# Embedding copies of 128 rows with their thirds on every third partition, and a product of 64 rows in quarters

## The chip, the core and the metric

The kernel runs on one core of one Trainium2 chip. The metric is the device time of one execution in microseconds (us). The core has a matmul engine (PE, TensorE; its weight loads are shown as PEld), DVE (VectorE), ACT (ScalarE), POOL (GpSimd) and SP (SyncE, which here only issues DMAs), and 16 DMA engines that move data between device memory and on-chip memory.

## The reference

The model looks up 39 embeddings of 32 numbers for each of 2048 samples, lets them interact in two layers, and feeds sums of the results through three dense layers:

```
e = stack(tbl_f[ids[:, f]] for f in range(39))              # (2048, 39, 32)
conv1 = einsum('bid,bjd,ijk->bkd', e, e, W1)                # 39 x 39 pairs -> 128
hidden1, final1 = conv1[:, :64], conv1[:, 64:]
conv2 = einsum('bid,bjd,ijk->bkd', e, hidden1, W2)          # 39 x 64 pairs -> 128
z = sum over d of concat(final1, conv2)
y = relu(relu(concat(z, dense) @ W_top1 + b1) @ W_top2 + b2) @ W_top3
```

All is computed in float32.

## The kernel before

**Tiles and chunks.** The 2048 samples are 16 tiles of 128, each cut into two chunks. A chunk holds 64 samples by 32 numbers, 2048 columns, in four slices of 512.

**hidden1** is the part that the change touches. The 780 unordered pairs of features (a feature with itself among them) are multiplied on DVE and summed over pairs on PE. For that a tile's embeddings are written to device memory (`xt`, one 8 KB row per feature and chunk: the spills, `xt<-emb`, with the first rows once more behind the last, `xt<-xt`), and five *copies* of them are loaded to on-chip memory by SP (`copies<-xt`). Copy 0 to 3 hold 117 rows, three thirds of 39; third g goes to partitions g, g+3, g+6 and so on, and holds the features rotated by `ROTATION[u][g]`. A product of two copies multiplies 117 pairs at once. `PRODUCTS` lists seven: product 0 is copies 0 and 4, product 1 is 0 and 1, then 0 and 2, 1 and 2, 0 and 3, 1 and 3, 2 and 3. Six products of 117 are 702 pairs; product 0 has the 78 that are left, in two thirds of copy 4, whose last third is zero.

Each product is taken in two *banks* of two slices. DVE (`multiply`, L757; in the last two chunks both slices at once, L752) writes the elementwise products of two slices to a ring of four slots (`blocks`); PE (`hidden_step`, L424) multiplies each with the weights `w_pairs`, slice c into columns 64c to 64c+63. The semaphore `multiplied` counts what DVE has finished, `hid_pairs` what PE has consumed. DVE runs three products ahead of PE.

**Loads.** `load_copy` issues one DMA for each third: 14 per chunk, 39 rows each. Copies 0 to 3 have two buffers, copy 4 has one. A buffer is loaded again when its last product of the chunk that held it is multiplied (`sp.wait_ge(multiplied, ...)`); the order on SP is copy 0, 4, 1, 2, 3, with the spills of the next tile in between and, at a tile's start, a wait for its spill.

**Other work.** PE also sums the second layer (`gram_group` L449, `final_sums` L466 and L471) and the dense layers; ACT sorts and copies their results; DVE transposes a tile's lookups (L733, once per tile) and the hidden sums (L779, twice per chunk); POOL gathers the lookups of 23 large tables row by row (L390). The 16 small tables are looked up by matmuls ahead of the first chunk, until some 148 us.

Of the kernel before, what the change touches and what calls it, by code (L numbers as in the profile page):

```python
# [30 lines left out]
THIRDS = 3  # L31
ROWS = THIRDS * F
PRODUCTS = [(0, 4), (0, 1), (0, 2), (1, 2), (0, 3), (1, 3), (2, 3)]
STEPS = len(PRODUCTS)
LAST = STEPS - 1
# [40 lines left out]
                                     for u, v in PRODUCTS if v < 4 for g in range(THIRDS)}  # L76
ROTATION.append((0, LEFT))
COPIES = len(ROTATION)

AGAIN = max(r for rs in ROTATION for r in rs)  # L80
XROWS = F + AGAIN


BANKS = 2
PAIR = [(0, 2), (1, 3)]
RING = 4
# [9 lines left out]
def since(count, first):  # L96
    return count >= first
# [6 lines left out]
def build(nc, dense, ids, hot_ids, hot_rows, stack_c, tables, pairs, finals, layers, xt, hot_t, hot_kept_rows, y_out):  # L104
    with ExitStack() as ctx:
# [10 lines left out]
        copies = sb("copies", [P, 2 * COPIES - 1, COLS], F32)  # L116
        x_copy = [[copies[0:ROWS, 4 * s + u if u < 4 else 8, :] for s in range(2 if u < 4 else 1)] for u in range(COPIES)]
        blocks = sb("blocks", [P, 2 * RING, SLICE], F32)
# [24 lines left out]

        w_mirrored = xdiag[:, :, :].rearrange("p a b -> p (a b)")[0:ROWS, 0:STEPS * (HID + HALF_HID)].rearrange("p (t k) -> p t k", t=STEPS)
        hot_table = [weights[0:HOT_P, n % TABLES * PART_WORDS:n % TABLES * PART_WORDS + 3 * HOT_C[n] * D].rearrange("p (c s d) -> p s c d", c=HOT_C[n], s=3)
# [75 lines left out]
        N_GROUPS = len(GROUPS)  # L221
        PAIRS_A_CHUNK = STEPS * BANKS
        PAIRS_A_TILE = 2 * PAIRS_A_CHUNK
# [3 lines left out]
        AT_ONCE = 12  # L227

        def pairs_done(chunk, t, bank):

            return PAIRS_A_CHUNK * chunk + BANKS * t + bank + 1

# [21 lines left out]
        def loads_done(u, tile, k):  # L254

            return 16 * len(ROTATION[u]) * (tile + 1 if len(x_copy[u]) == 2 else 2 * tile + k + 1)

        @block.sync
        def _(sp):
            sp.dma_start(ids_tile[0][:, :], ids_t[0]).then_inc(ids_loaded[0], 16)  # L260
            sp.dma_start(hot_in, hot_ids.rearrange("n b -> (n b)").rearrange("(p t) -> p t", p=P)).then_inc(hot_in_loaded, 16)
            sp.dma_start(w_pairs[0:ROWS, :, :], pairs[0]).then_inc(w1_loaded, 16)
            sp.dma_start(w_mirrored, pairs[1]).then_inc(w1_loaded, 16)
# [79 lines left out]

# [71 lines left out]
        def _(pe):  # L415

            def hidden_step(k, chunk, t):
                if t == 0 and since(chunk, 2):
                    pe.wait_ge(hid_turned, 2 * chunk - 2)
                for bank in range(BANKS):  # L420
                    pe.wait_ge(multiplied, pairs_done(chunk, t, bank))
                    for c in range(2):
                        at = 2 * ((PAIRS_A_CHUNK * k + BANKS * t + bank) % RING) + c
                        mm = nc.tensor.matmul(hidden[64 * c:64 * c + 64, k % 2, bank, :],  # L424
                                              w_pairs[0:ROWS, t, bank * HALF_HID:bank * HALF_HID + HID],
                                              blocks[0:ROWS, at, :], start=(t == 0), stop=(t == LAST))
                    mm.then_inc(hid_pairs, 1)
# [149 lines left out]
        def _(act):  # L577
# [132 lines left out]
            copy_rows(LOOKUPS - 1)  # L710
            act.wait_ge(cleared, 3)
            pair_body(0, True)
# [11 lines left out]
        def _(dve):  # L724
# [11 lines left out]
            def two_slices(tile, bank):  # L736
                return tile[:, :].rearrange("p (c b n) -> p c b n", c=2, b=BANKS)[:, :, bank, :]

            def multiply(p, k, t):
                chunk = 4 * p + k  # L740
                u, v = PRODUCTS[t]
                for w in (u, v):
                    if COPY_USES[w][0] == t:
                        dve.wait_ge(copied[w][k % len(x_copy[w])], loads_done(w, 2 * p + k // 2, k % 2))
                for bank in range(BANKS):
                    n = PAIRS_A_CHUNK * k + BANKS * t + bank
# [3 lines left out]
                    a, b = x_copy[u][k % len(x_copy[u])], x_copy[v][k % len(x_copy[v])]  # L750
                    if chunk >= CHUNKS - 2:
                        op = nc.vector.tensor_tensor(blocks[0:ROWS, at:at + 2, :], two_slices(a, bank),  # L752
                                                     two_slices(b, bank), ALU.mult)
                    else:
                        for c, q in enumerate(PAIR[bank]):
                            cols = slice(q * SLICE, (q + 1) * SLICE)
                            op = nc.vector.tensor_tensor(blocks[0:ROWS, at + c, :], a[:, cols], b[:, cols], ALU.mult)  # L757
                    op.then_inc(multiplied, 1)
# [42 lines left out]
            nc.vector.tensor_tensor(w_pairs[0:ROWS, :, :], w_pairs[0:ROWS, :, :], w_mirrored, ALU.add).then_inc(w_ready, 1)  # L801
            dve.wait_ge(w_ready, 1)
# [19 lines left out]

            dve.wait_ge(cleared, 3)
            dve.wait_ge(hot_consts_loaded, 32)
# [54 lines left out]
def layouts(W1, W2, W_top1, b_top1, W_top2, b_top2, W_top3, dense):  # L879
# [12 lines left out]
    W2 = W2.reshape(F, HID, CONV2)[ORDER].reshape(F * HID, CONV2)  # L892
    pairs = np.zeros((2, ROWS, STEPS, HID + HALF_HID), "float32")
    for t, (u, v) in enumerate(PRODUCTS):
        for g in range(min(len(ROTATION[u]), len(ROTATION[v]))):
            for i in range(F):
                a, b = (i + ROTATION[u][g]) % F, (i + ROTATION[v][g]) % F
                for side, row in enumerate([w1[a, b], w1[b, a]][0:1 if a == b else 2]):
                    pairs[side, THIRDS * i + g, t, 0:HID] = row[0:HID]
                    pairs[side, THIRDS * i + g, t, HID:] = row[0:HALF_HID]  # L900

# [48 lines left out]
```

## Time and profile before

| | |
|---|---|
| median of 3 runs | 873.08 us (869.61 to 877.34) |
| the profiled execution | 869.84 us, its span 867.7 us |
| granted TensorE clock, mean | 0.99 |
| PE busy | 820.2 us, 95% |
| DVE busy | 771.3 us, 89% |
| ACT busy | 601.3 us, 69% |
| POOL busy | 442.9 us, 51% |
| loads of copies | 448 DMAs of 312 KB |

Busy times are sums over the whole span; the first 148 us are lookups of the small tables and have other limits than the tiles behind them. The DMA share that the profile gives is a mean over the 16 engines.

### The profile page before, as it was taken

What the parts mean: (1) busy time and instruction counts of PE and PEld (TensorE: products, weight loads), DVE (VectorE), ACT (ScalarE), POOL (GpSimd) and SP (SyncE); (2) the same over time, 40 slices, a digit from 0 to 9 for tenths busy, and PEclk for the clock granted to TensorE, in tenths of its full rate; (3) what the DMA queues carried; (4) which work ended last, traced back from release to release, by engine and by line L of the source; (5) the groups of instructions that cost most, each with busy time, mean ns of one, the idle gap of its engine ahead of it and who ended that gap; (6) DMA issues with size and microseconds to landing.
All of it is one profiled execution on the core that took longest, in us unless ns stands there. A gap on an engine that the chain in (4) does not pass through costs nothing.

```text
span 867.7 us, 17074 instructions
## 1 busy us (share of the span) xinstructions
PE 820.2 (95%) x6232; PEld 487.7 (56%) x6232; DVE 771.3 (89%) x1340; ACT 601.3 (69%) x1587; POOL 442.9 (51%) x388
## 2 busy tenths in 40 slices
PE   1999889887999999999999999999999999999996
PEld 0566555222746565656565656565656474756566
DVE  5999899996899999999999999999999999999951
ACT  1333323286587878787878787878787878787873
POOL 5788840754355656565656564656565656400000
PEclk9999999998899999999999999999999999999999
DMA  5366677798888889888888898989898889886200
GB/s 130 132 149 149 190 214 231 181 257 246 253 241 278 245 252 256 255 246 249 258 234 260 239 278 241 255 233 250 221 256 231 248 238 267 245 272 205 94 2 1
DMA packets 143111, 188.29 MB, mean 217 GB/s; under 512 B 112362, under 2 KB 120762, under 8 KB 125044
## 3 DMA queue, kind: packets, MB, share of 16 engines
q1 hardware_dynamic: 128228, 178.40, 70.1%
q0 software_dynamic: 12288, 6.32, 5.3%
q10 hardware_dynamic: 2512, 2.49, 0.9%
q8 instruction: 49, 0.80, 0.4%
q14 instruction: 34, 0.28, 0.1%
HBM read 172.92 MB, written 19.21 MB: 221 GB/s over the span
## 4 chain that ended last, share of the span: by engine, by line
PE 61%; DVE 28%; DMA 4%; issue 3%; ACT 2%; SPq 1%; DVEq 0%; ACTq 0%
PE hidden L424 29%; DVE blocks L757 16%; PE sums L449 9%; PE sums L466 8%; PE hidden L515 4%; PE sums L491 3%; DVE arena L820 3%; DVE copies L820 3%; DVE turned L820 3%; DMA copies<-xt 3%; PE sums L471 3%; PE sums L481 2%; PE sums L483 2%; DVE turned L779 1%; ACT arena L614 1%
## 5 line engine op out<-in xcount | busy, mean ns | idle before, releaser
L390 POOL DMA_INDIRECT emb<-in_tbl,ids_tile x384 | 442.7, 1153 | 311.0 <-PE hidden L424 211.3
L757 DVE TENSOR_TENSOR blocks<-copies 117x512 f32<-117x512 f32 x840 | 519.5, 687 | 49.2 <-PE hidden L424 37.5
L424 PE MATMUL hidden<-blocks,w_pairs 117*64 117x512 f32 x1792 | 426.5, 604 | 13.3 <-DVE blocks L757 9.5
L614 ACT ACTIVATE arena<-sums 64x480 f32<-64x480 f32 (+2 forms) x936 | 293.0, 313 | 131.3 <-PE sums L449 116.6
L424 PEld LDWEIGHTS hidden<-blocks,w_pairs 117*64 117x64 f32 x1792 | 150.9, 137 | 213.2 <-issue 88.2
L449 PEld LDWEIGHTS sums<-xdiag,turned 64*103 64x103 f32 x2000 | 99.2, 168 | 77.1 <-issue 30.1
L602 ACT ACTIVATE xdiag<-turned 32x468 f32<-32x468 f32 (+1 forms) x256 | 118.8, 464 | 4.0 <-DVE turned L733 0.9
L449 PE MATMUL sums<-xdiag,turned 64*103 64x78 f32 x2000 | 113.2, 258 | 0.5
L585 ACT ACTIVATE hid_high<-hidden 32x512 f32<-32x512 f32 x128 | 75.3, 588 | 11.8 <-PE hidden L424 9.8
L466 PE MATMUL sums<-arena,weights 128*128 128x128 f32 x640 | 80.9, 283 | 0.5 <-ACT arena L614 0.5
L466 PEld LDWEIGHTS sums<-arena,weights 128*128 128x128 f32 x640 | 75.0, 194 | 3.0 <-ACT arena L614 0.6
L515 PE MATMUL hidden<-arena,weights 125*96 125x512 bf16 (+1 forms) x208 | 46.8, 380 | 18.7 <-DVE arena L820 18.5
L684 ACT ACTIVATE act<-hidden 96x896 bf16<-96x896 f32 x16 | 14.6, 912 | 51.4 <-PE hidden L515 51.4
L515 PE MATMUL hidden<-turned,weights 125*96 125x384 bf16 (+1 forms) x212 | 45.5, 371 | 4.0 <-DVE turned L820 4.0
L820 DVE TENSOR_SCALAR arena<-blocks,row_number 125x1024 bf16<-125x1024 int16 (+1 forms) x104 | 41.1, 469 | 7.4 <-DMA blocks<-hot_t 5.6
L684 ACT ACTIVATE hid_high<-hidden 96x1024 bf16<-96x1024 f32 x16 | 16.3, 1019 | 41.8 <-PE hidden L515 41.8
L820 DVE TENSOR_SCALAR turned<-blocks,row_number 125x896 bf16<-125x896 int16 (+1 forms) x106 | 41.0, 459 | 4.7 <-PE hidden L515 4.6
L515 PEld LDWEIGHTS hidden<-arena,weights 125*96 125x96 bf16 x208 | 25.4, 127 | 35.1 <-issue 19.4
L733 DVE STREAM_TRANSPOSE turned<-emb 128x1248 f32<-128x1248 f32 x16 | 39.4, 2463 | 0.0
L591 ACT ACTIVATE hidden<-hidden 32x512 f32<-32x512 f32 x64 | 36.2, 566 | 1.4
L515 PEld LDWEIGHTS hidden<-turned,weights 125*96 125x96 bf16 x212 | 25.9, 127 | 18.9 <-issue 5.1
L752 DVE TENSOR_TENSOR blocks<-copies 117x1024 f32<-117x1024 f32 x28 | 32.4, 1217 | 4.5 <-PE hidden L424 4.5
(49 smaller groups left out, 462.3 us busy)
## 6 DMA issues: line engine op xcount, KB each, us to landing
copies<-xt SPq DMA_DIRECT2D x448, 312.0 KB
blocks<-hot_t SPq DMA_DIRECT2D x16, 500.0 KB
emb<-in_tbl,ids_tile POOLq DMA_INDIRECT x384
xt<-emb SPq DMA_DIRECT2D x32, 152.0 KB, 12.0
xt<-xt SPq DMA_DIRECT2D x16, 304.0 KB
hot_kept_rows<-rows SPq DMA_DIRECT2D x8, 480.0 KB, 10.3
emb<-hot_kept_rows SPq DMA_DIRECT2D x15, 256.0 KB, 5.8
xt<-emb SPq DMA_DIRECT2D x32, 104.0 KB
```

The lines of the kernel that those rows point to most:

```text
L390: pool.indirect_dma_start(out=emb[u][:, f * D:(f + 1) * D], out_offset=None, in_=tables[f], in_offset=bass.IndirectOffsetOnAxis(ap=ids_til ...
L424: mm = nc.tensor.matmul(hidden[64 * c:64 * c + 64, k % 2, bank, :], w_pairs[0:ROWS, t, bank * HALF_HID:bank * HALF_HID + HID], blocks[0:RO ...
L449: mm = nc.tensor.matmul(into[0:GS, half, r * GM:(r + 1) * GM], gst[k // 2][rows, 2 * place + k % 2, :], xdiag[rows, place, :], start=True, ...
L466: mm = nc.tensor.matmul(fin_conv2, w_fin2[:, n, :], gram2[:, n, cols], start=(n == 0), stop=(n == FH - 1))
L515: mm = nc.tensor.matmul(hidden[0:3 * D, j % 2, bank, skip:512], upper[n][:, c, :], hot_ones[j][:, c, bank * 512 + skip:(bank + 1) * 512], ...
L585: op = nc.scalar.activation(hid_high[32 * q:32 * q + 32, :], hidden[32 * other:32 * other + 32, k % 2, bank, :], ACT.Copy)
L591: op = nc.scalar.activation(hidden[rows, k % 2, 0, :], hidden[rows, k % 2, 1, :], ACT.Copy)
L602: op = nc.scalar.activation(xdiag[rows, places, q % 2 * F:(q % 2 + 1) * F], gst[k // 2][rows, 2 * places.start + k % 2:2 * places.stop:2, ...
L614: op = nc.scalar.activation(out[:, :, cols].rearrange("p h (u b) -> p h u b", u=2), g[rows, i], ACT.Copy)
L733: nc.vector.transpose(gst[u][:, :, HID:GS].rearrange("p r f -> p f r"), emb[u][:, :].rearrange("p (f d) -> p f d", d=D)).then_inc(xt_ready, 1)
L757: op = nc.vector.tensor_tensor(blocks[0:ROWS, at + c, :], a[:, cols], b[:, cols], ALU.mult)
L820: nc.vector.tensor_scalar(hot_ones[j][:, c, skip:], hot_index[n][:, h * HALF_B + skip:(h + 1) * HALF_B], row_number[0:HOT_P, at + c:at + c ...
```

## The change

The four main copies get 128 rows: 117 as before and, in the last 11 partitions, the features 0 to 10 (copies 0 and 1) or 11 to 21 (copies 2 and 3). Products 1 and 6 thereby also hold 22 pairs of a feature with itself. 56 of the 78 pairs of product 0 are left, and copy 4 carries them in partitions 64 to 127: in runs of 17, 18, 18 and 11 rows. Product 0 multiplies these 64 rows of copies 0 and 4 alone. DVE does so with two instructions of 64 rows and 1024 columns; the first writes partitions 0 to 63 of one ring slot, the second partitions 64 to 127. PE takes the four slices as four matmuls of 64 rows by 64 columns, one in each quarter of its array. A chunk has 13 ring slots for 14. Each copy is loaded with four DMAs, 20 per chunk. Copy 4 is not cleared any more, and the pair weights have 128 rows.

```diff
-ROTATION.append((0, LEFT))
+EXTRA = P - THIRDS * F
+TAIL = THIRDS * F
+EXTRAS = [0, 0, EXTRA, EXTRA]
+MIDDLE = HALF_ROWS // THIRDS
+RUNS = [[(slice(g, TAIL, THIRDS), r, F) for g, r in enumerate(rs)] + [(slice(TAIL, P), EXTRAS[u], EXTRA)] for u, rs in enumerate(ROTATION)]
+RUNS.append([(slice(THIRDS * (MIDDLE + 1), TAIL, THIRDS), MIDDLE + 1 + LEFT, F - MIDDLE - 1),
+             (slice(HALF_ROWS, TAIL, THIRDS), MIDDLE - LEFT, F - MIDDLE), (slice(HALF_ROWS + 1, TAIL, THIRDS), MIDDLE, F - MIDDLE),
+             (slice(TAIL, P), LEFT, EXTRA)])
...
-        PAIRS_A_CHUNK = STEPS * BANKS
+        PAIRS_A_CHUNK = 1 + LAST * BANKS
...
-                elif v == 4:
-                    sp.wait_ge(cleared, 3)
-                elif chunk == 1:
+                elif chunk == 1 and v < 4:
                     sp.wait_ge(hot_looked, COPIES_FREE)
-                for g, r in enumerate(ROTATION[v]):
-                    sp.dma_start(x_copy[v][k % ahead][g::THIRDS, :],
-                                 xt[u, r:r + F, k, :]).then_inc(copied[v][k % ahead], 16)
+                for at, r, n in RUNS[v]:
+                    sp.dma_start(x_copy[v][k % ahead][at, :], xt[u, r:r + n, k, :]).then_inc(copied[v][k % ahead], 16)
...
+                if t == 0:
+                    pe.wait_ge(multiplied, pairs_done(chunk, 0, 0))
+                    for bank in range(BANKS):
+                        rows = slice(HALF_ROWS * bank, HALF_ROWS * (bank + 1))
+                        for c in range(2):
+                            at = 2 * (PAIRS_A_CHUNK * k % RING) + c
+                            mm = nc.tensor.matmul(hidden[64 * c:64 * c + 64, k % 2, bank, :],
+                                                  w_pairs[rows, 0, bank * HALF_HID:bank * HALF_HID + HID],
+                                                  blocks[rows, at, :], start=True, stop=False)
+                    mm.then_inc(hid_pairs, 1)
+                    return
...
+                if t == 0:
+                    n = PAIRS_A_CHUNK * k
+                    if since(chunk, 1):
+                        dve.wait_ge(hid_pairs, pairs_done(chunk, 0, 0) - RING)
+                    at = 2 * (n % RING)
+                    for bank in range(BANKS):
+                        op = nc.vector.tensor_tensor(blocks[HALF_ROWS * bank:HALF_ROWS * (bank + 1), at:at + 2, :],
+                                                     two_slices(a[HALF_ROWS:, :], bank), two_slices(b[HALF_ROWS:, :], bank), ALU.mult)
+                    op.then_inc(multiplied, 1)
+                    return
...
-            nc.vector.memset(x_copy[4][0], 0.0).then_inc(cleared, 1)
```

`HALF_ROWS` is 64, `MIDDLE` 21, `LEFT` 16. All other accesses to copies, blocks and pair weights go from 117 rows to 128.

On SP, the start of a tile's loads (copy 0, copy 4, then copy 1) stood before the change as

```order
L341 DMA copies<-xt 39x2048 [waits multiplied,spilled1]
L341 DMA copies<-xt 39x2048 x2
L341 DMA copies<-xt 39x2048 [waits multiplied]
L341 DMA copies<-xt 39x2048
L341 DMA copies<-xt 39x2048 [waits multiplied]
```

and stands now as

```order
L351 DMA copies<-xt 39x2048 [waits multiplied,spilled1]
L351 DMA copies<-xt 39x2048 x2
L351 DMA copies<-xt 11x2048
L351 DMA copies<-xt 17x2048 [waits multiplied]
L351 DMA copies<-xt 18x2048 x2
L351 DMA copies<-xt 11x2048
L351 DMA copies<-xt 39x2048 [waits multiplied]
```

Copy 0 goes from three transfers to four, copy 4 from two to four, under the same waits; nothing changes its place.

On DVE, the first product of a chunk, behind the transpose of a tile's lookups (`copied4_0` counts the landed loads of copy 4), stood before as

```order
L733 STREAM_TRANSPOSE turned<-emb 128x39x32 [waits hot_rows_loaded1,gathered1_2,gram_filled,gathered1_1,gathered1_0]
L757 TENSOR_TENSOR blocks<-copies 117x512 [waits hid_pairs,copied4_0,copied0_0]
L757 TENSOR_TENSOR blocks<-copies 117x512
L757 TENSOR_TENSOR blocks<-copies 117x512 [waits hid_pairs]
L757 TENSOR_TENSOR blocks<-copies 117x512
L757 TENSOR_TENSOR blocks<-copies 117x512 [waits hid_pairs,copied1_0]
```

and stands now (for a neighbouring tile) as

```order
L753 STREAM_TRANSPOSE turned<-emb 128x39x32 [waits hot_rows_loaded0,gathered0_2,gram_filled,gathered0_1,gathered0_0]
L772 TENSOR_TENSOR blocks<-copies 64x1024 [waits hid_pairs,copied4_0,copied0_0]
L772 TENSOR_TENSOR blocks<-copies 64x1024
L786 TENSOR_TENSOR blocks<-copies 128x512 [waits hid_pairs,copied1_0]
L786 TENSOR_TENSOR blocks<-copies 128x512
```

Four instructions became two of twice the width, with one wait for PE where there were two.

## Rows read from the trace of the kernel before

**Rows 1.** The page's slices of the span: 40 equal slices, tenths busy.

```profile
PE   1999889887999999999999999999999999999996
...
DMA  5366677798888889888888898989898889886200
```

**Rows 2.** Timeline of DVE: start us, length us; first and eleventh of eleven transposes.

```profile
273.85 2.47 DVE L733 STREAM_TRANSPOSE turned<-emb 128x1248 f32<-128x1248 f32 x1
...
704.41 2.46 DVE L733 STREAM_TRANSPOSE turned<-emb 128x1248 f32<-128x1248 f32 x1
```

**Rows 3.** Stretches: busy us (and instructions) of each engine, clock, DMA share, GB/s.

```profile
core 0: us, PE busy (x) PEld busy (x) DVE busy (x) ACT busy (x) POOL busy (x), PEclk, DMA share, GB/s
273.85:704.41 430.56, 428.19 (x3402) 259.22 (x3402) 401.30 (x652) 350.31 (x951) 252.62 (x230) 1.00 0.88 248
```

**Rows 4.** DMA queues from 770 to 790 us: packets, MB, share of 16 engines.

```profile
DMA packets 833, 5.14 MB, mean 257 GB/s; under 512 B 207, under 2 KB 207, under 8 KB 207
...
q1 hardware_dynamic: 830, 5.10, 82.5%
...
copies<-xt SPq DMA_DIRECT2D x16, 312.0 KB
```

**Rows 5.** DMA queues from 24.0 to 25.4 us: one transfer of 125 rows (`blocks<-hot_t`, 500 KB).

```profile
DMA packets 46, 0.19 MB, mean 135 GB/s; under 512 B 0, under 2 KB 0, under 8 KB 46
...
q1 hardware_dynamic: 46, 0.19, 32.7%
```

**Rows 6.** DMA queues from 103 to 104 us, 125 and 39 rows queued together.

```profile
q1 hardware_dynamic: 51, 0.29, 82.1%
...
blocks<-hot_t SPq DMA_DIRECT2D x1, 500.0 KB
...
copies<-xt SPq DMA_DIRECT2D x1, 312.0 KB
```

**Rows 7.** DMA queues from 797.8 to 798.6 us, behind a pause.

```profile
DMA packets 43, 0.28 MB, mean 348 GB/s; under 512 B 9, under 2 KB 9, under 8 KB 9
...
q1 hardware_dynamic: 43, 0.28, 85.3%
```

**Rows 8.** Waits of the whole span: us in total, times, longest us.

```profile
DVE blocks L757 <- DMA copies<-xt: 6.7, 5, 3.5
```

**Rows 9.** Timelines of PE and DVE: banks of `hidden_step`, and multiplications.

```profile
510.21 3.65 PE L424 MATMUL hidden<-blocks,w_pairs 117*64 117x512 f32 x16
...
506.86 9.79 DVE L757 TENSOR_TENSOR blocks<-copies 117x512 f32<-117x512 f32 x16
```

**Rows 10.** Tile `copies`: ns min/median/max of one, first and last start us.

```profile
L757 DVE TENSOR_TENSOR blocks<-copies x840: 641/683/734, 142.2 to 789.7; 117x512 f32<-117x512 f32 x168
L341 SPq DMA_DIRECT2D copies<-xt x448: 720/729/8202, 100.8 to 803.2; - x150
...
L752 DVE TENSOR_TENSOR blocks<-copies x28: 1181/1219/1227, 793.0 to 831.5; 117x1024 f32<-117x1024 f32 x28
```

**Rows 11.** Timeline of DVE at the start; in brackets the idle time before.

```profile
5.04 1.76 DVE L799 MEMSET copies<- 117x2048 f32 x1 [0.37 <-issue]
8.26 0.86 DVE L801 TENSOR_TENSOR w_pairs<-w_pairs,xdiag 117x672 f32<-117x672 f32 x1 [1.46 <-DMA xdiag<-in_pairs]
```

**Rows 12.** Timeline of SP: issues of one tile that are not copies.

```profile
504.67 1.82 SPq L313 DMA_DIRECT2D xt<-emb  x2
...
507.27 0.36 SPq L287 DMA_DIRECT2D emb<-hot_kept_rows  x1
...
529.98 3.89 SPq L313 DMA_DIRECT2D xt<-emb  x2
...
541.23 1.34 SPq L313 DMA_DIRECT2D xt<-emb  x2
```

**Rows 13.** Stretch from 809 to 811 us, columns as in rows 3.

```profile
809.00:811.00 2.00, 2.00 (x22) 1.92 (x20) 2.00 (x3) 1.67 (x4) 0.00 (x0) 1.00 0.51 160
```

**Rows 14.** Stretch from 200 to 244 us, columns as in rows 3.

```profile
200.00:244.00 44.00, 38.37 (x256) 20.58 (x254) 31.84 (x51) 28.48 (x75) 18.82 (x19) 0.84 0.89 259
```

More of the change, by code:

```diff
@@ L31 @@
 THIRDS = 3
-ROWS = THIRDS * F
+HALF_ROWS = P // 2
 PRODUCTS = [(0, 4), (0, 1), (0, 2), (1, 2), (0, 3), (1, 3), (2, 3)]
@@ L76 @@
                                      for u, v in PRODUCTS if v < 4 for g in range(THIRDS)}
-ROTATION.append((0, LEFT))
-COPIES = len(ROTATION)
-AGAIN = max(r for rs in ROTATION for r in rs)
+EXTRA = P - THIRDS * F
[6 more added lines that the diff above has]
+             (slice(TAIL, P), LEFT, EXTRA)])
+COPIES = len(RUNS)
+AGAIN = max(r + n for runs in RUNS for _, r, n in runs) - F
 XROWS = F + AGAIN
@@ L116, in build @@
         copies = sb("copies", [P, 2 * COPIES - 1, COLS], F32)
-        x_copy = [[copies[0:ROWS, 4 * s + u if u < 4 else 8, :] for s in range(2 if u < 4 else 1)] for u in range(COPIES)]
+        x_copy = [[copies[:, 4 * s + u if u < 4 else 8, :] for s in range(2 if u < 4 else 1)] for u in range(COPIES)]
         blocks = sb("blocks", [P, 2 * RING, SLICE], F32)
@@ L227, in build, with pair_of @@
         AT_ONCE = 12
+        def pair_of(t, bank):
+            return 1 + BANKS * (t - 1) + bank if t else 0
         def pairs_done(chunk, t, bank):
-            return PAIRS_A_CHUNK * chunk + BANKS * t + bank + 1
+            return PAIRS_A_CHUNK * chunk + pair_of(t, bank) + 1
         def gram_places(k, chunk, j):
@@ L254, in loads_done @@
         def loads_done(u, tile, k):
-            return 16 * len(ROTATION[u]) * (tile + 1 if len(x_copy[u]) == 2 else 2 * tile + k + 1)
+            return 16 * len(RUNS[u]) * (tile + 1 if len(x_copy[u]) == 2 else 2 * tile + k + 1)
         @block.sync
@@ L261, in _ @@
             sp.dma_start(hot_in, hot_ids.rearrange("n b -> (n b)").rearrange("(p t) -> p t", p=P)).then_inc(hot_in_loaded, 16)
-            sp.dma_start(w_pairs[0:ROWS, :, :], pairs[0]).then_inc(w1_loaded, 16)
+            sp.dma_start(w_pairs[:, :, :], pairs[0]).then_inc(w1_loaded, 16)
             sp.dma_start(w_mirrored, pairs[1]).then_inc(w1_loaded, 16)
@@ L422, in hidden_step @@
                     for c in range(2):
-                        at = 2 * ((PAIRS_A_CHUNK * k + BANKS * t + bank) % RING) + c
+                        at = 2 * ((PAIRS_A_CHUNK * k + pair_of(t, bank)) % RING) + c
                         mm = nc.tensor.matmul(hidden[64 * c:64 * c + 64, k % 2, bank, :],
-                                              w_pairs[0:ROWS, t, bank * HALF_HID:bank * HALF_HID + HID],
-                                              blocks[0:ROWS, at, :], start=(t == 0), stop=(t == LAST))
+                                              w_pairs[:, t, bank * HALF_HID:bank * HALF_HID + HID],
+                                              blocks[:, at, :], start=False, stop=(t == LAST))
                     mm.then_inc(hid_pairs, 1)
@@ L710, in _ @@
             copy_rows(LOOKUPS - 1)
-            act.wait_ge(cleared, 3)
+            act.wait_ge(cleared, 2)
             pair_body(0, True)
@@ L744, in multiply @@
                         dve.wait_ge(copied[w][k % len(x_copy[w])], loads_done(w, 2 * p + k // 2, k % 2))
+                a, b = x_copy[u][k % len(x_copy[u])], x_copy[v][k % len(x_copy[v])]
+                if t == 0:
[8 more added lines that the diff above has]
+                    return
                 for bank in range(BANKS):
-                    n = PAIRS_A_CHUNK * k + BANKS * t + bank
+                    n = PAIRS_A_CHUNK * k + pair_of(t, bank)
                     if since(chunk, 1) or n >= RING:
@@ L756, in multiply @@
                             cols = slice(q * SLICE, (q + 1) * SLICE)
-                            op = nc.vector.tensor_tensor(blocks[0:ROWS, at + c, :], a[:, cols], b[:, cols], ALU.mult)
+                            op = nc.vector.tensor_tensor(blocks[:, at + c, :], a[:, cols], b[:, cols], ALU.mult)
                     op.then_inc(multiplied, 1)
@@ L798, in _ @@
             nc.vector.tensor_copy(hot_narrow, hot_in).then_inc(hot_cast, 1)
[L799 removed]
             dve.wait_ge(w1_loaded, 32)
[L801 removed]
+            nc.vector.tensor_tensor(w_pairs[:, :, :], w_pairs[:, :, :], w_mirrored, ALU.add).then_inc(w_ready, 1)
             dve.wait_ge(w_ready, 1)
@@ L821, in indices_to_ones @@
                                             row_number[0:HOT_P, at + c:at + c + 1], None, ALU.is_equal).then_inc(ones_ready, 1)
-            dve.wait_ge(cleared, 3)
+            dve.wait_ge(cleared, 2)
             dve.wait_ge(hot_consts_loaded, 32)
@@ L892, in layouts, with place @@
     W2 = W2.reshape(F, HID, CONV2)[ORDER].reshape(F * HID, CONV2)
-    pairs = np.zeros((2, ROWS, STEPS, HID + HALF_HID), "float32")
+    pairs = np.zeros((2, P, STEPS, HID + HALF_HID), "float32")
+    def place(row, t, a, b):
+        for side, weight in enumerate([w1[a, b], w1[b, a]][0:1 if a == b else 2]):
+            pairs[side, row, t, 0:HID] = weight[0:HID]
+            pairs[side, row, t, HID:] = weight[0:HALF_HID]
     for t, (u, v) in enumerate(PRODUCTS):
-        for g in range(min(len(ROTATION[u]), len(ROTATION[v]))):
+        for g in range(THIRDS if t else 0):
             for i in range(F):
[L897 to L900, printed above, removed]
+                place(THIRDS * i + g, t, (i + ROTATION[u][g]) % F, (i + ROTATION[v][g]) % F)
+        if t and EXTRAS[u] == EXTRAS[v]:
+            for m in range(EXTRA):
+                place(TAIL + m, t, EXTRAS[u] + m, EXTRAS[v] + m)
+    for m in range(EXTRA):
+        place(TAIL + m, 0, m, m + LEFT)
+    for i in range(MIDDLE + 1, F):
+        place(THIRDS * i, 0, i, (i + LEFT) % F)
+        place(THIRDS * i + 2, 0, i, i)
+    for i in range(EXTRA + LEFT, MIDDLE + 1 + LEFT):
+        place(THIRDS * i + 1, 0, i, i - LEFT)
+    pairs[:, 0:HALF_ROWS, 0] = pairs[:, HALF_ROWS:, 0]
     fin2 = np.zeros((FH, P, CONV2), "float32")
```

6 lines of the change are left out of this document (2 added, 4 removed).

## The prediction

> **What bounds the kernel now.** I read the page's slices first: from about 220 us to 800 us PE is busy nine tenths or more of every slice, and the DMA line stands at 8 to 9 [rows 1]. So the stretch is even, and one period of it can be priced. The transpose of a tile's lookups, one per tile, gives the period: ten tiles from 273.85 to 704.41 us, 43.06 us each [rows 2]. In the same stretch PE is busy 428.19 of 430.56 us (42.8 per tile) and DVE 401.30 (40.1), at a granted TensorE clock of 1.00 [rows 3]. By these rows alone PE is the bound and DVE has 3 us to spare.
>
> The DMA share needs a second look, because it is a mean over 16 engines. Between 770 and 790 us gathers and spills are over and only copies move: 16 transfers of 39 rows are issued, and the share is 82.5%, that is 13.2 engines of 16, for 20 us without a gap [rows 4]. 39 is 13 times 3. Between 24.0 and 25.4 us one transfer of 125 rows runs alone: 32.7%, 5.2 engines; 125 is 5 times 25 [rows 5]. A transfer is thus cut into equal shares, on as many engines as divide its rows, and there is no sixteenth engine with a smaller rest. It is also always the same engines that are taken: with a transfer of 125 rows and one of 39 rows queued together, 82.1% is 13.1 engines, not 13 and 5 side by side [rows 6]. So three engines stand nearly idle while thirteen never rest.
>
> What one 8 KB row costs on its engine: in company 264 us (82.5% of 16 times 20) over 623 packets above 512 B, 0.42 us [rows 4]; just after a pause, when nothing is congested, 10.9 us over 34 packets, 0.32 us [rows 7]. The sum per tile for one of the thirteen: 28 transfers, 3 rows each, 84 rows at 0.42 are 35.3 us. All other transfers: a share of 0.88 of 43.06 us is 37.9 us per engine [rows 3], less the copies' 1092 rows at 0.42 over 16 engines (28.7), leaves 9.2 us. Together 44.5 us in a tile of 43.06: the thirteen are full, and my prices are 3% long, since records of neighbouring rows overlap (13.2 where 13 can work). I take the factor 0.97 along. PE and thirteen DMA engines thus bound the kernel together. DVE waits little for copies, 6.7 us in all [rows 8], since they are loaded about a chunk ahead.
>
> **The change, part by part.**
>
> PE. A product takes two banks of two matmuls; 16 records in 3.65 us are four banks, 0.91 us each [rows 9]. Product 0 costs 1.82 us per chunk now. In quarters it is one step: 0.91 us if all four lie side by side, as the two column halves do now, 1.82 us if the two row halves follow one another; no row shows four quarters of this size. That is 41.0 to 42.8 us per tile. It hides under the DMA below; were that cover gone, it would give at most 1.8 us per tile.
>
> DVE. Four multiplications of 512 columns, 0.61 us each (16 in 9.79 us [rows 9]), become two of 1024. The nearest row has 1024 columns in 117 rows, 1.22 us at most [rows 10], and the rows of a tile work side by side. So 2.45 us become 2.3 to 2.4 per chunk: nothing. DVE stays at 40 us, under cover. The 11 more rows cost it nothing.
>
> The removed memset of copy 4 took 1.76 us, but behind it DVE waited 1.46 us for the weights to land [rows 11]: the wait grows, worth 0.
>
> SP. 28 issues per tile become 40. One takes 0.73 us [rows 10]; an issue of 11 rows is not shown, and lies between 0.36 us (the shortest here, of 128 rows) and 0.73. With 0.04 us between issues 40 cost up to 31 us, and the spills and the other issues some 9 us (7.4 in the rows shown [rows 12], and two short ones): 40 us. It fits the tile forecast below, and would be no cover to spare in one of 41.
>
> The DMA engines. A chunk had 14 transfers of 39 rows. It gets 12 of 39, 5 of 11, 2 of 18, and one of 17: 576 rows for 546. By equal shares 39 goes to 13 engines, 11 to 11, 18 to 9, and 17, which nothing but 1 and 17 divides, to one engine. If the sets are nested, as those of 125 and 39 are, the first engine gets 36 + 5 + 4 + 17 = 62 rows per chunk for 42; eight engines 45, two 41, two 36. The loads of a chunk are complete only when the first engine is done, and copy 4, which carries the 17, is wanted by the first product.
>
> Per tile that engine has 124 rows. 90 of them run while its neighbours move theirs; 12.4 engines of 13 then work, so slightly under 0.42: I take 0.41, 36.9 us. The other 34 it moves alone, at 0.32: 10.9 us. With 9.2 for the rest, 57.0, times 0.97: **55.3 us per tile** for 43.06, +12.2. Bounds: all rows at 0.32, 47.4 us (+4.3); all at 0.42 without the factor, 61.3 (+18.2).
>
> The Trainium skill says on this point ("DMA: Bandwidth & Descriptors", section "Why a DMA increments its semaphore by 16 and not by 1") that a transfer uses the largest number of engines, up to 16, that divides its slowest dimension, the lowest-numbered ones first; its own example is that 127 partitions go to a single engine. By that rule the 17 rows go to the first engine, the even spread below has no chance, and the 13 and 5 engines of the rows above agree.
>
> The sum, on the profiled execution's 869.84 us (its span 867.7 and 2.1 around it): tiles 1 to 14, 14 times 12.2, are +171. Tile 0: its loads are issued from 100.8 us, the first multiplication comes at 142.2 [rows 10], so one chunk's 20 extra rows hide and the other's show, 20 times 0.37, +7 (0 to 17). Tile 15 has no gathers and spills beside it: 47.8 us for 43.06, +5. The end: the last copies land near 810 (share 0.51 of the stretch to 811 [rows 13]) and the last multiplication ends at 832.7 [rows 10], a lead of 22 us. When loads set the pace, only the three products that need copy 3 are left after they land, six instructions of 1.22 us, 7 us: -15. Sum: **1038 us**. Bounds: 869.84 + 60 - 15 = 915 and 869.84 + 255 + 17 + 9 - 15 = 1136. The median of the runs shown is 873.08, 0.4% above the profiled execution, and nothing is added for that.
>
> **Rivals.**
>
> Even spread, faster: the 17 rows are shared like 18, on nine engines, and fewer congested rows bring the price down. Then the fullest engine has 47 rows per chunk, 94 per tile: at 0.32, 39.3 us, under PE's 41.2 (43.06 less 1.82), so PE paces: 15 times -1.8, **843 us**. The turning point is the row's price: below 0.374 us the engine is done within 43.06 us ((94 x 0.374 + 9.2) x 0.97). For it: rows run at 0.32 after a pause [rows 7]. Against: both counts seen are cut equally, and with thirteen engines still full the price stays at 0.42.
>
> Even spread, slower: the same at 0.42 is 48.7 x 0.97 = 47.2 us, 14 times +4.1 and some 10 less at the end: **917 us**. Even without the single-engine transfer the change loads the full engines more.
>
> Clock: PE idles 14 us of each tile of 55. Around 200 to 244 us, after it had stood waiting (busy 38.37 of 44), the granted clock was 0.84 in the mean [rows 14], so part of it at the lower of its two levels (1.2 GHz, 0.50), where elsewhere it is 1.00 (2.4 GHz). Here 41.2 us of PE work passes 55 only below a mean of 0.75; at 0.70 it takes 58.9, 14 times 3.6 more: **1088 us**.
>
> The quarters do not overlap: PE saves nothing, and under the DMA bound the time stays at 1038.
>
> **How the numbers follow.** The first engine as the bound: 0.84 (quarters included). Clock below 0.75: 0.05. Even spread at the full price: 0.05. Even spread and faster: 0.05. No change: 0.01. The predicted time is 1038 us. The range, 925 to 1120 us, leaves out the even spreads and the edges of the first case near its bounds, some 0.15. Two runs of this kernel differ by up to 0.9%, so 1% is what can be told from no change: faster 0.05, same 0.02, slower 0.93.
>
> **What would show it.** In the even stretch the DMA share falls clearly below 0.88, since only one engine stays full, while DVE's waits for copies rise from 6.7 us to over 100. The period of the transposes 47 to 61 us. PE idle a quarter of the time, in gaps before product 0. A transfer of 17 rows that lands 5 us or more after its first row. The prediction is wrong if PE stays busy 99% of it, if the share there rises above 0.88, or if the period stays under 43 us: then the 17 rows were spread.

## The result, and the profile after

The changed kernel takes 1117.07 us (median of 10 runs, 1111.74 to 1122.12) against 872.80 us before (10 runs, 869.57 to 877.34): 1.279 times the time, interval 1.276 to 1.283. The forecast was 1038 us with a range to 1120. The direction and the mechanism came as forecast; the loss is 244 us where 165 were forecast. Its span is 1115.4 us, for 867.7.

First the slices of the changed kernel (tenths busy, answering [rows 1]). PE falls from nine to seven or eight tenths, the DMA line from 8 or 9 to 5 to 8, in turns:

```profile
PE   3998976655888788886878788887888878978887
...
PEclk9999998767989989898989888889898898889899
DMA  4466676688686858586767676777768585858600
```

The same ten tiles as in [rows 2] and [rows 3], from the fourth transpose to the fourteenth, in DVE's timeline (start us, length us) and as a stretch (busy us and instructions of each engine, granted clock, DMA share, GB/s):

```profile
320.64 2.46 DVE L753 STREAM_TRANSPOSE turned<-emb 128x1248 f32<-128x1248 f32 x1
...
907.18 2.47 DVE L753 STREAM_TRANSPOSE turned<-emb 128x1248 f32<-128x1248 f32 x1
```

```profile
320.64:907.18 586.54, 474.79 (x3404) 245.38 (x3403) 400.66 (x612) 350.71 (x951) 233.06 (x231) 0.89 0.73 189
```

A tile takes 58.65 us for 43.06. DVE has as much to do as before (400.66 us for 401.30). PE is busy 81% of the time for 99%, and the DMA share fell from 0.88 to 0.73. That fits one full engine among sixteen, which a mean hides; by itself it does not show it, as a kernel bound by SP's issues has the same share of 0.73 (the last experiment).

The waits of the whole span (us in total, times, longest us), which answer [rows 8], and the chain of work that ended last (shares of the span):

```profile
DVE blocks L772 <- DMA copies<-xt: 154.6, 28, 12.4
PE hidden L435 <- DVE blocks L772: 116.8, 31, 11.7
...
DVE blocks L786 <- DMA copies<-xt: 104.4, 68, 3.4
DVE blocks L772 <- issue: 24.9, 3, 11.2
```

```profile
DMA 43%; DVE 27%; SPq 17%; PE 7%; issue 5%; ACT 2%; ACTq 0%; DVEq 0%
DMA copies<-xt 40%; DVE blocks L786 17%; SPq L351 15%; PE hidden L535 4%; DVE turned L848 2%; DVE copies L848 2%; DVE arena L848 2%; DVE turned L808 2%; PE sums L486 1%; PE hidden L444 1%; ACT arena L634 1%; SPq L325 1%; DMA blocks<-hot_t 1%; DMA hot_kept_rows<-rows 1%; DMA xt<-emb 1%
```

DVE's waits for copies rise from 6.7 us to 264 (with 5.1 in the last two chunks). The largest sits before product 0 (L772), in 28 of 32 chunks, 5.5 us each: product 0 is the one that reads copy 4, which carries the run of 17 rows. Three more waits before it, 24.9 us in chunks 1 to 3, have no releaser in the profile. PE's wait before its quarters (L435) is the same wait one step on.

How one chunk goes is seen in one stretch. DVE's timeline (the idle time before, and what ended it, in brackets):

```profile
506.04 2.46 DVE L772 TENSOR_TENSOR blocks<-copies 64x1024 f32<-64x1024 f32 x2 [8.29 <-DMA copies<-xt]
510.77 2.50 DVE L786 TENSOR_TENSOR blocks<-copies 128x512 f32<-128x512 f32 x4 [2.28 <-DMA copies<-xt]
```

SP's timeline of the same time, and the DMA queues from 514 to 516 us (packets, share of 16 engines):

```profile
500.33 16.87 SPq L325 DMA_DIRECT2D xt<-emb  x2
517.24 8.06 SPq L351 DMA_DIRECT2D copies<-xt  x8
...
535.78 1.31 SPq L325 DMA_DIRECT2D xt<-emb  x2
```

```profile
DMA packets 28, 0.05 MB, mean 26 GB/s; under 512 B 22, under 2 KB 22, under 8 KB 22
...
q1 hardware_dynamic: 28, 0.05, 6.7%
```

Two issues of a spill take SP 16.87 us (the first 0.64, the second 16.18), where two of the same kind take 1.31 us later. Near the end of that time the share is 6.7%, 1.07 engines of 16, and 6 rows move in 2 us, 3 per us: one engine works off its rows, the other fifteen have next to nothing, and SP, which could give them work, does not come back from its issue. That the first engine's queue was full is my inference; no row names it. The pair at a tile's start is held in each of the ten tiles, for 14.6 to 16.9 us. Being held is not new: in the kernel before the same pair takes 3.9 to 10.1 us in its ten tiles, as here:

```profile
314.66 10.08 SPq L313 DMA_DIRECT2D xt<-emb  x2
```

The Trainium skill ("DMA: Bandwidth & Descriptors", section "Queues, rings and completion order") says that a queue has one ring on each DMA engine, worked off in ring order; the 1.07 engines of the stalled stretch agree with rows queued on one ring alone.

Where the 248 us of the two spans came from, by the starts of the transposes (16 in each trace), beside the forecast's terms:

| stretch | before us | after us | more | forecast |
|---|---|---|---|---|
| start to transpose 1 | 147.0 | 147.9 | 0.9 | 0 |
| transposes 1 to 4 | 126.8 | 172.7 | 45.9 | 31.4 |
| 4 to 14 | 430.6 | 586.5 | 156.0 | 122 |
| 14 to 16 | 86.0 | 119.3 | 33.3 | 24.4 |
| transpose 16 to the end | 77.3 | 89.0 | 11.6 | -10 |

### The profile page after: what moved, and what is told of

It reads as the page before. It is cut to its first block, busy times and chain, and to the rows that moved or that the text cites. A ratio compares the mean times of both kernels' runs of the same rounds, so it can differ in the third digit from the quotient of the medians.

```text
span 1115.4 us, 17204 instructions
## 1 busy us (share of the span) xinstructions
PE 885.5 (79%) x6232; PEld 469.1 (42%) x6232; DVE 769.1 (69%) x1279; ACT 602.1 (54%) x1587; POOL 417.3 (37%) x388
## 4 chain that ended last, share of the span: by engine, by line
DMA 43%; DVE 27%; SPq 17%; PE 7%; issue 5%; ACT 2%; ACTq 0%; DVEq 0%
DMA copies<-xt 40%; DVE blocks L786 17%; SPq L351 15%; PE hidden L535 4%; DVE turned L848 2%; DVE copies L848 2%; DVE arena L848 2%; DVE turned L808 2%; PE sums L486 1%; PE hidden L444 1%; ACT arena L634 1%; SPq L325 1%; DMA blocks<-hot_t 1%; DMA hot_kept_rows<-rows 1%; DMA xt<-emb 1%
## 5 line engine op out<-in xcount | busy, mean ns | idle before, releaser
L399 POOL DMA_INDIRECT emb<-in_tbl,ids_tile x384 | 417.1, 1086 | 557.4 <-PE hidden L444 382.2
L786 DVE TENSOR_TENSOR blocks<-copies 128x512 f32<-128x512 f32 x720 | 446.7, 688 | 113.4 <-DMA copies<-xt 104.4
L444 PE MATMUL hidden<-blocks,w_pairs 128*64 128x512 f32 x1536 | 431.3, 687 | 78.8 <-DVE blocks L786 70.6
L444 PEld LDWEIGHTS hidden<-blocks,w_pairs 128*64 128x64 f32 x1536 | 116.3, 149 | 346.5 <-DVE blocks L786 252.5
L772 DVE TENSOR_TENSOR blocks<-copies 64x1024 f32<-64x1024 f32 x64 | 78.2, 1222 | 180.0 <-DMA copies<-xt 154.6
L435 PE MATMUL hidden<-blocks,w_pairs 64*64 64x512 f32 x256 | 49.1, 844 | 116.8 <-DVE blocks L772 116.8
L605 ACT ACTIVATE hid_high<-hidden 32x512 f32<-32x512 f32 x128 | 75.3, 589 | 11.6 <-PE hidden L444 9.7
L435 PEld LDWEIGHTS hidden<-blocks,w_pairs 64*64 64x64 f32 x256 | 9.0, 164 | 123.2 <-issue 111.9
L704 ACT ACTIVATE act<-hidden 96x896 bf16<-96x896 f32 x16 | 14.6, 913 | 51.0 <-PE hidden L535 51.0
```

What stands on the lines that cost most here:

```text
L399: pool.indirect_dma_start(out=emb[u][:, f * D:(f + 1) * D], out_offset=None, in_=tables[f], in_offset=bass.IndirectOffsetOnAxis(ap=ids_til ...
L605: op = nc.scalar.activation(hid_high[32 * q:32 * q + 32, :], hidden[32 * other:32 * other + 32, k % 2, bank, :], ACT.Copy)
L772: op = nc.vector.tensor_tensor(blocks[HALF_ROWS * bank:HALF_ROWS * (bank + 1), at:at + 2, :], two_slices(a[HALF_ROWS:, :], bank), two_slic ...
L786: op = nc.vector.tensor_tensor(blocks[:, at + c, :], a[:, cols], b[:, cols], ALU.mult)
```

## The experiments

In what follows a period is the mean of the ten spacings from the fourth transpose to the fourteenth. For each kernel I also work out the mean price of an 8 KB row as the prediction did: DMA share (280 to 700 us) times period times 16 engines, less 9.2 us of other transfers on each of 16 engines, divided by the copies' rows of a tile. The kernel before gives (0.88 x 43.06 x 16 - 147) / 1092 = 0.42 us; the 9.2 us were worked out with this very price, so this repeats it and does not measure it anew. For the changed kernel the share is that of its ten tiles, 0.73; from 280 to 700 us it is 0.72, which makes its price 0.01 us lower. Of each edit the main lines are shown; the counts up to which a load's semaphore is waited for go along with them.

**One row more: 18 for 17.** Nothing but 1 and 17 divides 17; 18 goes to nine engines if the equal shares hold.

```diff
-RUNS.append([(slice(THIRDS * (MIDDLE + 1), TAIL, THIRDS), MIDDLE + 1 + LEFT, F - MIDDLE - 1),
+RUNS.append([(slice(THIRDS * MIDDLE, TAIL, THIRDS), MIDDLE + LEFT, F - MIDDLE),
```

> The changed kernel with one number different: the run of 17 rows of copy 4 gets one unused row more in front (partition 63, which no product reads) and is 18 rows long, which divides by 9. Number of transfers, waits and order stay. Theory A (one engine carries the 17 rows, and that engine sets the pace): the fullest engine has 47 rows per chunk instead of 62; at 0.42 to 0.45 us a row a tile takes 47 to 50 us for the 58.65 of the changed kernel, and the time falls to 915 to 955 us. Rival B (20 transfers per chunk and 5% more rows are what costs, on SP's issues or in total bytes): nothing changes, 1100 to 1120 us.

976.87 us, 1.121 times the time of before (1.116 to 1.126), so 140 us less than the change as it stands, with one row more loaded. The period is 50.66 us. The stretch from 280 to 700 us, and the quarters in PE's timeline:

```profile
280.00:700.00 420.00, 371.81 (x2846) 205.52 (x2846) 334.48 (x509) 288.47 (x783) 200.80 (x190) 0.95 0.84 220
```

```profile
501.67 1.09 PE L435 MATMUL hidden<-blocks,w_pairs 64*64 64x512 f32 x8
502.68 1.94 PE L444 MATMUL hidden<-blocks,w_pairs 128*64 128x512 f32 x8
```

The DMA share is 0.84 again and product 0 is waited for 11.3 us in all. Rival B, which had issues or bytes as the cost, falls: neither is less here. But 977 is above the 915 to 955 expected: something else costs 20 to 60 us, and DVE still waits 131.9 us for copies before the other products. The price of a row is (0.84 x 50.66 x 16 - 147) / 1154 = 0.46 us.

**The transfer of 17 rows by itself,** and one of 18 in its place, given to the kernel before as dead loads (into a third of copy 4 whose weights are zero).

```diff
+                if v == 4:
+                    sp.dma_start(x_copy[v][k % ahead][2:2 + THIRDS * 17:THIRDS, :],
+                                 xt[u, 0:17, k, :]).then_inc(copied[v][k % ahead], 16)
```

> The kernel before with one transfer more per chunk: 17 rows into the third of copy 4 whose weights are zero. Nothing else of the change is in it. Theory A: the first engine has 59 rows per chunk for 42, a tile takes 53 to 55 us, and the time is 990 to 1030 us. Rival B: one transfer in 15 and 3% more rows cost 3% at most, under 900 us.

> As the kernel before with a dead transfer of 17 rows, but of 18 rows, which go to nine engines, 2 rows each. Theory A: 44 rows per chunk on the fullest engines, 44 to 45 us a tile, 880 to 900 us, over 100 us under the variant with 17 rows though it moves more. Rival B: the same as with 17 rows.

With 17 rows 1011.83 us, ratio 1.160 (1.154 to 1.166), period 52.52; with 18 rows 885.28 us, ratio 1.018 (1.010 to 1.026), period 44.47. The rest of the change is absent from both, so the 127 us between them are the count of rows alone. The stretch from 280 to 700 us with 17 rows and with 18, and DVE's waits with 17:

```profile
280.00:700.00 420.00, 372.72 (x2720) 195.15 (x2718) 320.50 (x521) 280.10 (x759) 188.81 (x184) 0.96 0.74 207
```

```profile
280.00:700.00 420.00, 411.04 (x3216) 239.45 (x3216) 379.77 (x619) 331.78 (x901) 237.13 (x219) 1.00 0.87 245
```

```profile
DVE blocks L760 <- DMA copies<-xt: 161.7, 90, 8.7
```

The share of 0.74 is close to the changed kernel's, and DVE waits for copies 161.7 us, where the changed kernel has 264. 18 rows cost 1.4 us per tile and 17 cost 9.5. The Trainium skill's rule ("DMA: Bandwidth & Descriptors", section "Why a DMA increments its semaphore by 16 and not by 1": the most engines, up to 16, that divide the slowest dimension, here the rows) agrees with these two prices.

**The transfers of 11 rows by themselves.** Five of them per chunk, again dead, in the kernel before; then the same with another destination (every eleventh partition of another buffer), and with another source (rows of a table).

```diff
+                sp.dma_start(copies[ROWS:, 4 * (k % ahead) + v if v < 4 else 8, :],
+                             xt[u, 0:P - ROWS, k, :]).then_inc(copied[v][k % ahead], 16)
```

> The kernel before with a dead transfer of 11 rows behind every copy, five per chunk, into the partitions 117 to 127 that nothing reads: what the transfers of 11 rows cost by themselves. Eleven engines get 5 rows more per chunk, 47 for 42. Theory A with an even price of a row (0.42 us): 47 us a tile, 905 to 925 us. Theory C (eleven engines that write eleven neighbouring partitions at once hinder each other, 0.8 us or more a row, and this made the rows of the changed kernel dearer than forecast): 50 to 52 us a tile, 960 to 1000 us.

> The kernel before with the same five dead transfers of 11 rows per chunk, but from the third chunk on they go to every eleventh partition of a buffer that is free by then, and not to the partitions 117 to 127. The variant with neighbouring partitions took 954 us, 49.0 us a tile, so a row of these transfers cost 0.59 us on its engine where 0.42 was forecast. Theory C (eleven engines writing neighbouring partitions hinder each other): the price falls to 0.42, 47 us a tile, 915 to 930 us. Theory D (a row costs more as soon as more rows are under way, wherever they go): 950 to 960 us again.

> The kernel before with five dead transfers of 11 rows per chunk into the partitions 117 to 127, but read from a table in device memory that no other transfer reads in these stages, and not from the rows of which three other transfers read the same ones. Theory E (reads of the same device rows hinder each other): 915 to 930 us. Theories C and D: 950 to 960 us.

954.16 us (ratio 1.096, 1.089 to 1.104), 947.78 (1.086, 1.081 to 1.090) and 954.53 (1.090, 1.084 to 1.096); periods 48.96, 48.40 and 49.34. The stretch of the first:

```profile
280.00:700.00 420.00, 388.01 (x2929) 219.38 (x2929) 345.03 (x561) 298.71 (x810) 210.78 (x199) 0.97 0.86 235
```

Ten rows more for an engine cost 5.9 us of period, 0.59 each, where 0.42 was to be expected; 954 lies between theories A and C. The intervals of the three overlap, if only just: where the rows go and where they come from explain a few us of it at most, so neither C nor E is the cause of the whole. All rows became dearer: (0.86 x 48.96 x 16 - 147) / 1202 = 0.44 us.

**What the kernels are worth without their loads.** From the third chunk on a copy gets one transfer of 13 rows only; first the kernel before, then the changed one (its loop is cut in the same way).

```diff
-                for g, r in enumerate(ROTATION[v]):
+                for g, r in enumerate(ROTATION[v][0:None if chunk < 2 else 1]):
+                    n = F if chunk < 2 else 13
```

> The kernel before, with only one transfer of 13 rows per copy from the third chunk on (5 per chunk for 14), so that products use old rows: it leaves loads out, all work on PE, DVE, ACT and POOL stays. What the engines take without the bound of the copies' loads. PE is busy 42.8 of 43.06 us in the full kernel, so 42.8 us a tile and 860 to 870 us are expected; far less would mean that PE only looked full.

> The changed kernel with the same cut in its loads (one transfer of 13 rows per copy from the third chunk on). Against the light variant of the kernel before it shows what the quarters alone are worth. The four matmuls of a quarter step start within 20 ns of each other in the trace, so a chunk saves 0.8 to 0.9 us of PE: 41.2 us a tile, 835 to 845 us, if PE is the bound without the loads. If DVE's 40 us with the ring's waits are the next bound, or the quarters gain nothing, 855 to 870 us.

859.68 us (0.984, 0.980 to 0.987) and 862.52 us (0.986, 0.983 to 0.990). The stretch from 280 to 700 us of the one and of the other:

```profile
280.00:700.00 420.00, 417.75 (x3328) 253.64 (x3328) 392.49 (x635) 340.99 (x924) 243.82 (x224) 1.00 0.28 62
```

```profile
280.00:700.00 420.00, 413.12 (x3391) 238.11 (x3389) 399.37 (x609) 347.67 (x945) 242.39 (x230) 1.00 0.30 65
```

With the loads nearly gone (share 0.28), the kernel before keeps its period to the hundredth, 43.06 us: PE alone is enough to set it, and what was gained lies ahead of it (transposes 1 to 4: 116.6 us for 126.8). The changed kernel gets 42.27 us, 0.8 less. Its chain of waits has DVE at 43%, ACT at 24% and PE at 23%, where the light kernel before has PE at 64%: the others now hold part of the chain, and DVE is busy 399.37 of 420 us. Which of them keeps it at 42.27 no run takes apart, and PE is still busy 413.12 us. With loads for nothing the change could by this earn some 15 x 0.8 = 12 us, an estimate; the first two chunks, which still load 17 rows, take them back here (transposes 1 to 4: 128.9 us).

**The rest of the loss.** The kernel with 18 rows, without the transfers of 11.

```diff
-                for at, r, n in RUNS[v]:
+                for at, r, n in RUNS[v][0:None if chunk < 2 else -1]:
```

> The version of the experiment before with the run of 18 rows instead of 17, and without the five transfers of 11 rows of every chunk from chunk 2 on (their partitions keep what chunks 0 and 1 left there, so the output is not the reference's). The first engine then carries 84 rows per tile in 30 transfers, against 94 rows in 40 transfers with them (50.66 us per tile measured), 88 rows in 30 transfers for the kernel before with a dead transfer of 18 rows (44.47 us per tile measured). Theory A, what the first engine must carry sets the pace and the quarters hide behind it: the period of the transposes falls to 42.5 to 45 us and the time to 865 to 900 us. Rival B, something else in the change (the quarters, the stacked slices, copies of 128 partitions) holds the kernel: the period stays above 47 us and the time above 920 us.

885.09 us (1.019, 1.011 to 1.027), period 44.17, as theory A had it:

```profile
280.00:700.00 420.00, 404.45 (x3238) 223.11 (x3237) 382.17 (x583) 332.98 (x905) 229.75 (x219) 1.00 0.85 231
```

So the changed kernel's 15.6 us of period are: 8.0 for the run of 17 (58.65 to 50.66), 6.5 for the transfers of 11 (to 44.17), and 1.1 for all else, the three runs of 18 in their place among it. Added to the kernel before one by one, the transfer of 17 and those of 11 cost 9.5 and 5.9, together 15.4: the two ways agree. The quarters, the stacked slices and the 128 partitions cost at most 1.1 us of a tile.

**Rows or transfers?** To see whether a transfer costs an engine time besides its rows: 39 dead rows in one transfer, and the same rows in three (the edit shown).

```diff
+                if v == 4:
+                    for j in range(3):
+                        sp.dma_start(x_copy[v][k % ahead][2 + 39 * j:39 * (j + 1):THIRDS, :],
+                                     xt[u, 13 * j:13 * (j + 1), k, :]).then_inc(copied[v][k % ahead], 16)
```

> The kernel before with one dead transfer of 39 rows more per chunk, into the third of copy 4 that no weight reads. It spreads over 13 engines, three rows each: the first engine goes to 90 rows per tile in 30 transfers. Theory R, only rows count: the period is the same as that of the run beside this one with the same rows in three transfers, about 45 us, and the time 885 to 910 us. Theory F, each transfer costs an engine a fixed time of a quarter to a third of a microsecond besides its rows: here a period of 44.5 to 45.5 us and a time of 885 to 905 us.

> The kernel before with the same 39 dead rows per chunk as the run beside this one, but in three transfers of 13 rows, one row per engine: 90 rows per tile for the first engine, now in 34 transfers. Theory R, only rows count: the same time as the run beside this one within 6 us. Theory F, a fixed cost per transfer and engine of a quarter to a third of a microsecond: four more transfers per tile, so 1.0 to 1.3 us per tile longer than that run and 15 to 20 us in all.

905.19 us (1.039, 1.033 to 1.045) and 916.34 us (1.050, 1.044 to 1.057). By the whole time this lies between the theories; in the even stretch the periods are 45.71 and 45.95, only 0.24 us apart, where a fixed cost per transfer asked for 1.0 to 1.3. So F falls as a price of the engines there, and what makes up the rest of the 11 us is not settled (in the profiled executions 6.1 of 13 us lie in the last two spacings, 94.0 us for 87.9). The first run shows something else: 6 rows more on each of the thirteen engines cost 2.65 us of period, 0.44 each. The thirteen had almost no slack in the kernel before.

**All loads in two parts,** 26 and 13 rows: the same rows on the same engines to the same places, in twice the transfers.

```diff
+                    for i, n in ((0, 26), (26, 13)):
+                        sp.dma_start(x_copy[v][k % ahead][g + THIRDS * i:g + THIRDS * (i + n) - 2:THIRDS, :],
+                                     xt[u, r + i:r + i + n, k, :]).then_inc(copied[v][k % ahead], 16)
```

> The kernel before with every copy's 39 rows loaded by two transfers, 26 rows and 13, which is two rows and one row on the same 13 engines: the same 84 rows per tile and engine to the same places, in 56 transfers in place of 28. Theory R, only rows count: the same time as the kernel before, 865 to 880 us. Theory F, each transfer costs an engine a fixed time besides its rows, 0.17 us by the two runs that differ in 39 dead rows in one transfer or three (905.2 and 916.3 us, four transfers per tile): 28 times 0.17 is 4.8 us per tile, less up to 0.5 us that the kernel before has free, so 4.3 to 4.8 us per tile and 935 to 955 us. Between 885 and 930 us the fixed cost is there but smaller, or is partly hidden.

998.33 us (1.142, 1.134 to 1.149), period 51.96: slower than either theory said, and for a third reason. The stretch, SP's timeline and the chain of waits:

```profile
280.00:700.00 420.00, 376.42 (x2738) 211.12 (x2734) 325.80 (x528) 285.36 (x778) 195.91 (x188) 0.94 0.73 204
```

```profile
399.86 16.18 SPq L342 DMA_DIRECT2D copies<-xt  x21
416.42 2.14 SPq L313 DMA_DIRECT2D xt<-emb  x2
418.61 7.79 SPq L342 DMA_DIRECT2D copies<-xt  x10
```

```profile
SPq 33%; DVE 18%; DMA 12%; PE 10%; issue 5%; ACT 1%; ACTq 0%; DVEq 0%
```

SP issues almost without a pause, 0.77 us each (16.18 by 21), and heads the chain: it waits for others 16.6 of these 420 us, 2.1 per tile. 56 issues at 0.77 are 43.1 us, and the spills and other issues of this tile take 6.3: with the waits 51.5 of the 51.96. SP is the bound. The DMA share is down to 0.73, and a row costs (0.73 x 51.96 x 16 - 147) / 1092 = 0.42 us, as before; but the engines have room here, so this says little of a row's price on full ones.

## Why the prediction was right, and where it was off

**The equal shares and the single engine: shown.** 17 rows go to one engine: 127 us between two kernels that differ in this alone, 140 us between the changed kernel and the same with 18, and 1.07 engines at work in the stalled stretch. That 18 go to nine was not seen directly; the 1.4 us per tile fit it, 0.35 for each of the four rows that an engine then gets.

**PE and thirteen engines at their limit together in the kernel before: shown.** Without loads nothing gets faster in the even stretch (43.06 us), and six rows more per engine cost 2.65 us.

**55.3 us per tile: right in its form, too small by 3.3.** The term that was mis-sized is the price of a row in company, 0.41, taken from the kernel before as if it were a constant. In the changed kernel the mean is (0.73 x 58.65 x 16 - 147) / 1152 = 0.47. The 90 rows at 0.47 are 42.3 us for 36.9. The 34 lone rows cost 9.46 us per tile as dead transfers, 0.28 each, where 0.32 was forecast; since six rows take 2 us in the stalled stretch, 0.33 each, part of their time was hidden there. Then 0.97 x (42.3 + 9.5 + 9.2) = 59.2, for 58.65 measured (60.5 with the forecast's 10.9 for the lone rows). The same sum gives 0.97 x (94 x 0.46 + 9.2) = 50.9 us for the kernel with 18 rows (50.66 measured), 48.9 for the first kernel with dead transfers of 11 (94 rows at 0.438; 48.96), and 45.9 for the one with 39 dead rows (90 at 0.424; 45.71). This is not an independent check of the price, which comes from the same periods; it fits a fullest engine that stays full in each of them. Why a row gets dearer with short transfers beside the long ones is open. Destination and source explain little (948 to 955 us). The number of transfers alone does not do it at 34 a tile: 39 dead rows in three leave the price at (0.87 x 45.95 x 16 - 147) / 1170 = 0.42.

**The two ends: wrong.** The forecast gave the end 15 us back, because the lead of the loads would vanish, and 5 us for tile 15. From the last transpose the time got 11.6 us longer, for 10 forecast as gained. The last multiplications of before end 22 us after the last copies land; here DVE waits for copies until 1065.3 us and ends at 1078.7, still 13 us later, so 9 of the 15 us came back. That leaves some 21 us more: 1.7 behind the last multiplication (36.7 us for 35.0) and 19 for tile 15, for which 5 were forecast. Its chunks wait 13.3 us for copies, in six waits, the longest two here, with the end of the multiplications:

```profile
1032.96 2.46 DVE L772 TENSOR_TENSOR blocks<-copies 64x1024 f32<-64x1024 f32 x2 [4.05 <-DMA copies<-xt]
...
1059.11 2.46 DVE L772 TENSOR_TENSOR blocks<-copies 64x1024 f32<-64x1024 f32 x2 [4.19 <-DMA copies<-xt]
...
1074.06 4.63 DVE L782 TENSOR_TENSOR blocks<-copies 128x1024 f32<-128x1024 f32 x4 [0.68 <-PE hidden L444]
```

At the start the second and third spacing are 65.6 and 65.1 us; before they are 49.8 and 43.9, so the forecast's +12.2 gives 62.0 and 56.1. 3.3 of each excess is the row's price, which accounts for the second; some 5.6 us of the third are left, and their cause is open.

**PE's quarters: right that they overlap.** In the kernel with 18 rows the four matmuls of a chunk's product 0 (eight records, two for each) start at 501.67 us, and the next product starts at 502.68, at a granted clock of 1.00: 1.01 us for 1.82, near the 0.91 said for quarters side by side. Without the cover of the loads they were worth 0.8 us per tile, where at most 1.8 was said.

**DVE: nothing, as forecast.** Two multiplications of 64 rows take 2.46 us, for four in 2.45. The memset that went away is worth nothing either: behind it DVE waits 3.67 us for the weights, for 1.46.

**SP: the price of an issue was right, the held issues were left out.** Where SP is the bound an issue takes 0.77 us, as forecast (0.73 and 0.04 between issues). The 9 us of spills and other issues came from the one of the ten tiles with the shortest pair of spills at its start, 3.89 us; the others have up to 10.1, and those of the changed kernel up to 16.9. So from 280 to 700 us SP waits for others only 39.2 us (89.1 before): else it issues or is held. By my inference rows queued on one engine hold it, and the other fifteen then starve too; SP has 17% of the chain. How much of a tile the hold adds to the first engine's own time is not separated by any run. Issues alone are not the cause: 17 and 18 dead rows need the same number, and differ by 8.1 us per tile.

**Rivals.** Both even spreads fall with 17 against 18. The kernel with 18 rows is the slower even spread as a kernel: 917 was said for it, 977 measured, again the price of a row. The clock falls to 0.89, but stays above 0.75 (0.77 in the lowest tile, from 190 to 255.6 us), and PE still idles 11 us of a tile. DVE's products wait 9.2 us for PE in the whole span, for 42.0 before: the loads cover what the clock costs. Of the signs named, the share (0.73), the waits (264 us) and the period came as written; PE idles a fifth instead of a quarter, since part of its work runs at the lower clock (0.50 from 506 to 514 us, after PE had been busy 0.09 us from 502 to 508). When the 17 rows land is in no row.

## What to carry to other kernels

Count a load's time on the fullest DMA engine, not on the mean: here 17 rows, which no number from 2 to 16 divides, ran on a single engine, and with one row more in that transfer the kernel was over 100 us faster. Before splitting loads into more and shorter ones, price two things: the issuing queue (0.77 us each here, a bound at 56 per 52 us) and the rows, which cost about a tenth more in this company. And where two resources are at their limit together, as PE and thirteen DMA engines were here, relieving one earned next to nothing, while loading the other cost at once.

## What was not expected

An issue held for 16 us, at the end of which one engine of sixteen worked. A row's price that rose from 0.42 to 0.47 us with short transfers among the long ones: by the single runs those of 11 raise it (0.44), one of 17 or 18 rows per chunk does not (0.42). And the version with the even run of 18 is still 12% slower than the kernel before: no kernel here that loads everything beats that one.
